# The value products of two attention steps issued together in the odd steps

**Trace summary.** The page is one execution under the profiler, slowest core; times in us unless marked ns, Lnnn a source line. Parts: engine busy times, 40 slices in busy tenths (PEclk is TensorE's granted clock), DMA queues, the critical chain, the costliest instruction groups (busy, mean ns, idle before and its releaser), DMA issues.

```text
span 764.7 us, 12596 instructions
## 1 busy us (share of the span) xinstructions
PE 672.2 (88%) x3616; PEld 337.7 (44%) x3616; DVE 498.5 (65%) x791; ACT 425.6 (56%) x842; POOL 238.4 (31%) x236
## 2 busy tenths in 40 slices
PE   3787659699999999999999999788669899999980
PEld 3675532133333333333333333433547677777750
DVE  5899888578888888888888886375267433232320
ACT  3665345467777777777777777455122234343430
POOL 8433232312434224430002221001744024444441
PEclk9999898899999999999999999899979999999995
DMA  8799769665677976787634500100795524545334
GB/s 268 275 241 361 138 228 167 101 97 104 177 163 145 212 185 188 163 164 140 92 57 69 101 1 2 55 0 9 269 427 189 155 51 86 86 80 86 59 45 125
DMA packets 80954, 106.36 MB, mean 139 GB/s; under 512 B 15616, under 2 KB 62890, under 8 KB 79949
## 3 DMA queue, kind: packets, MB, share of 16 engines
q1 hardware_dynamic: 70400, 78.04, 43.6%
q0 software_dynamic: 10512, 27.79, 14.0%
HBM read 62.10 MB, written 45.60 MB: 141 GB/s over the span
## 4 chain that ended last, share of the span: by engine, by line
PE 71%; issue 13%; DVE 5%; POOL 4%; DMA 3%; another core or an unknown queue 2%; SPq 1%; ACT 0%; POOLq 0%; DVEq 0%; ACTq 0%
PE psO L1450 16%; PE psS L1423 15%; PE psM L1405 12%; PE psH L1668 8%; PE psY L1694 4%; POOL parts L575 3%; PE psH L1624 2%; PE psH L1665 2%; PE psX L1518 1%; PE psH L1679 1%; PE psX L1656 1%; PE psY L1691 1%; PE psO L1493 1%; DMA acc<-ysb,zg 1%
## 5 line engine op out<-in xcount | busy, mean ns | idle before, releaser
L795 ACT ACTIVATE pr<-psS 128x512 f32<-128x512 f32 x488 | 266.6, 595 | 108.8 <-PE psS L1423 108.7
L1058 DVE TENSOR_REDUCE mneg<-psM 128x1 f32<-128x1024 f32 x240 | 282.6, 1220 | 68.1 <-PE psM L1405 68.0
L1423 PE MATMUL psS<-qst,kst 99*128 99x512 bf16 x488 | 154.3, 389 | 11.2 <-DMA qst<-msb 10.7
L1450 PE MATMUL psO<-pr,vt 128*32 128x512 f32 x1024 | 138.5, 613 | 0.0
L1405 PE MATMUL psM<-kst,qst 96*128 96x512 bf16 x480 | 128.0, 387 | 6.4 <-DVE mneg L1058 4.1
L1423 PEld LDWEIGHTS psS<-qst,kst 99*128 99x128 bf16 x488 | 40.0, 97 | 160.0 <-ACT pr L795 130.0
L705 POOL DMA_INDIRECT acc<-ysb,zg x39 | 60.2, 1542 | 100.6 <-DMA acc<-ysb,zg 54.7
L1294 DVE TENSOR_TENSOR rg<-psH,rs 128x256 f32<-128x256 f32 x39 | 16.6, 425 | 90.3 <-ACT rs L906 83.2
L1405 PEld LDWEIGHTS psM<-kst,qst 96*128 96x128 bf16 x480 | 46.3, 98 | 65.6 <-DVE mneg L1058 10.6
L561 POOL TENSOR_TENSOR msb<-mcp,none 16x128 bf16<-16x128 f32 x16 | 6.2, 389 | 209.8 <-ACT mcp L772 209.7
L1668 PE MATMUL psH<-wall,zgT 128*128 x234 | 65.0, 413 | 0.0
(11 more groups left out here) (240 smaller groups left out, 855.2 us busy)
## 6 DMA issues: line engine op xcount, KB each, us to landing
kst<-k_parts SPq DMA_DIRECT2D x96, 128.0 KB, 5.8
w_parts<-wraw POOLq DMA_DIRECT2D x14, 768.0 KB, 4.7
wall<-w_parts SPq DMA_DIRECT2D x7, 1536.0 KB
v_pad<-vst SPq DMA_DIRECT2D x16, 512.0 KB, 7.7
vt<-v_pad SPq DMA_DIRECT2D x16, 512.0 KB, 7.6
wraw<-wexp POOLq DMA_DIRECT2D x9, 768.0 KB, 6.3
k_parts<-parts SPq DMA_DIRECT2D x16, 384.0 KB, 5.8
qst<-q_parts SPq DMA_DIRECT2D x96, 64.0 KB, 5.6
```

What stands on the lines that cost most here:

```text
L795: nc.scalar.activation(pr[:, slot, j], score_bank(s, j), ACT.Exp, scale=SCALE).then_inc(e_done, 1)
L1058: V.tensor_reduce(mneg[:, parity, i:i + 1], psM[:, i % 2], X_AXIS, ALU.max, negate=True).then_inc(m_free, 1)
L1423: mm(score_bank(s, j), kst[:, slot, j, kt * P:(kt + 1) * P], qst[:, slot, j], start=True, stop=True).then_inc(s_full, 1)
L1450: last = mm(psO[j * VW:(j + 1) * VW, u % 2], vt[:, u, k, j * VW:(j + 1) * VW], pr[:, k % 4, j], start=(k == 0), stop=(k == KT - 1), skip_g ...
```

**Starting point.**

- time, median of 3 runs: 764.62 us (763.82 to 765.73)
- profiled execution, span: 764.7 us
- busy PE / DVE / ACT / POOL: 88% / 65% / 56% / 31%
- chain that ended last, PE's share: 71%
- of it value products, scores, maximum tiles: 16%, 15%, 12%
- granted clock, 200 to 300 us: 1.00
- PE busy, 200 to 300 us: 100.00 us
- DVE busy, 200 to 300 us: 82.48 us
- ACT busy, 200 to 300 us: 76.73 us

**Task.**

```python
q = split_heads(layernorm(x) @ Wq.T + bq, 16)
k = split_heads(ctx @ Wk.T + bk, 16)
v = split_heads(ctx @ Wv.T + bv, 16)
score = einsum('bhqd,bhkd->bhqk', q, k) / sqrt(16)
attn = softmax(score, axis=-1)
out = einsum('bhqk,bhkd->bhqd', attn, v)          # heads joined, then @ Wo.T + bo
x = x + tanh(g_xattn) * out_projected
# then x = x + tanh(g_ffn) * moe(layernorm(x)): one shared and 8 routed experts, top 2
```

**Patch.** The value products leave the even steps. In an odd step `k` those of `k - 1` and of `k` are issued one after the other, between the same two pairs of scores. The two waits that stood at the first value products of a unit move to the same place in step 1.

```diff
             def values(b, u, k):
 
                 n = 4 * b + u
-                if k == 0:
-
-                    pe.wait_ge(mt_copied, n + 1)
-                    pe.wait_ge(v_ld[u], 16 * (b + 1))
                 pe.wait_ge(e_done, 2 + 4 * (8 * n + k + 1))
                 for j in range(HG):
                     last = mm(psO[j * VW:(j + 1) * VW, u % 2], vt[:, u, k, j * VW:(j + 1) * VW], pr[:, k % 4, j],
@@
                     score(0)
                     score(1)
-                    values(b, u, k)
+                    if k == 1:
+
+                        pe.wait_ge(mt_copied, n + 1)
+                        pe.wait_ge(v_ld[u], 16 * (b + 1))
+                    if k % 2:
+                        values(b, u, k - 1)
+                        values(b, u, k)
                     score(2)
                     score(3)
                     for j, off, i in tiles:
```

**Outcome.** The kernel now needs 5.1% more time.

The changed kernel takes 805.34 us (median of 4 runs, 804.17 to 808.51) against 765.17 us for the kernel before in the same session: a ratio of 1.0508, 95% interval 1.0464 to 1.0552. The profiled execution spans 803.6 us, 38.9 us more than before.

A forecast was written before the change was run, and what follows sets the result against it. TensorE was taken to set the pace in attention: a pair of steps at 6.50 us against 5.77, less 0.08 for the seam, so 0.65 us over 57 pairs, 37 us, giving 802 us, range 791 to 813.

The forecast's parts named there:

- The uncovered wait: Even steps of attention: four scores in a row wait for two banks, 1.74 us ahead of the maximum tiles.
- The odd step: Odd steps of attention: 0.58 + 2.00 + 1.31 us, with ScalarE idle for about a microsecond it cannot use.
- The seam between two blocks of value products: Odd steps: two blocks of value products back to back may overlap, estimated to save 0.08 us a pair of steps.
- the switch from scores to value products: TensorE in attention: about 0.14 us (0.58 less 0.44), taken off the even step's 1.88 us.
- the step that failed: From step 114 on: scores have four banks, the wait is gone, and the last steps may give one or two microseconds back.

**Why the prediction held in the total and missed in the last units.**

The forecast was 802 us (791 to 813), slower, and 805.34 us were measured. The main cause of the slowdown is an uncovered wait for score banks: 0.90 us in every even step. About 0.35 us of it comes back in the pair of steps by other ways, which leaves 0.56 us a pair in the rows of the middle of attention, for 57 pairs. There are two banks for four score tiles, so the second pair of scores in a step waits for ScalarE to read the first pair. Value products between the pairs had covered this; the change takes them out of every second step. That the total came so close is in part luck: up to step 115 the change cost 35.3 us where 37 were forecast, and behind it 4.2 us where one or two were expected back.

**The uncovered wait.** The forecast took the even step at 2.61 us from the opening of attention, where four scores already followed each other without work between. It measured 2.65 us. Three runs show that this wait is the cause. With value products behind all four scores in every step, neither paired nor late, the kernel took 868.3 us: 0.86 us more in each step. With a bank for each score tile the wait was gone (four scores took 0.87 us instead of 1.78), and the paired order was then the faster one: 752.4 us against 763.9 with four banks and value products in every step (both with row maxima over half of the keys, to free the banks). From the first score of attention to a mark at the same place of all programs, behind step 115, pairing costs 35.5 us with two banks and saves 12.9 us with four. The difference, 48.4 us over 58 pairs, is 0.83 us a pair, close to what the wait costs in a step.

The Trainium skill, "PSUM — Partial Sum Buffer", section "Specifications (TRN2)", gives 8 banks of 512 float32 values for each partition. The kernel's buffers agree: 4 banks for the maxima, 2 for the scores, 2 for the value products. This is why the four-bank runs had to take two from the maxima.

**The odd step.** The forecast was that the doubled value products leave ScalarE idle for about a microsecond. It was 1.31 us. The step was put at 3.89 us, less what the two blocks of value products save at their seam, and took 3.69.

**The seam between two blocks of value products.** It was put at 0.08 us, with no row behind it: the trace of the kernel before shows no two blocks in a row. Sixteen products take 1.85 us from their start to the next score (333.26 to 335.11 in the changed kernel's timeline), against twice 1.00: 0.15 us. A further term was read too large. Before, the switch from scores to value products took 0.58 us, of which 0.05 was a remainder of the bank wait (0.53 once the odd step had a free bank). This made the odd step 0.05 us too long in the forecast. It also made the even step too short, as the switch was taken off there at 0.14 us and not 0.09. The two slips cancel, which is luck, and what is left is the seam: a pair lasts 6.34 us rather than the 6.42 of the forecast.

Against the kernel before this is 0.56 us a pair (6.34 less 5.78). The parts add up to nearly that: 0.90 us of wait, less 0.10 for the remainders that both steps had before, less the 0.25 that pairing saves where no wait is mixed in, is 0.55. The rows leave something out, as 35.3 us over 58 pairs are 0.61. A whole unit of four pairs takes 25.92 us instead of 23.52, or 0.60 a pair, mainly because two of its eight steps start behind a transpose, and these had no remainder of a wait before. And in step 114, where the maximum tiles end, TensorE idled 1.53 us for VectorE rather than 0.54, as the value products no longer fill that wait.

The Trainium skill, "TensorEngine Tiling (Array Packing)", section "Key Properties", states that changing the tiling mode drains TensorE. The traces fit this without proving it: in the rows of a pair the value products are the only ones on column tiles (128×32), and with four banks, where no wait is mixed in, one block of sixteen instead of two of eight saves 0.25 us a pair (5.67 less 5.42). No run changed the tiling alone, and the type changes at the same place (bf16 to f32).

**The last two units: the step that failed.** The forecast was that, with four banks from step 114 on, the last steps "may give one or two microseconds back". Behind step 115 they took 4.2 us more (64.3 us against 60.1). There the routing chain runs between the steps, TensorE often waits for VectorE, and no maximum tiles are left. The forecast had no term for this wait. The value products cover it too, and the change takes them out of the even steps, where they did so. The second round of router logits shows it, with the logits at full speed in both kernels. The kernel before:

```profile
520.06 1.09 PE L1529 MATMUL psX<-idn,zx 128*128 128x128 f32 x8
...
521.51 1.06 PE L1450 MATMUL psO<-pr,vt 128*32 128x512 f32 x8
...
523.15 0.62 PE L1542 MATMUL psO<-zT,gwH 128*8 128x512 f32 x2
...
525.08 1.07 PE L1450 MATMUL psO<-pr,vt 128*32 128x512 f32 x8
...
526.61 1.05 PE L1549 MATMUL psO<-idn,a_in 8*128 8x8 f32 x8
```

The changed kernel:

```profile
557.53 1.09 PE L1531 MATMUL psX<-idn,zx 128*128 128x128 f32 x8
...
560.63 0.63 PE L1544 MATMUL psO<-zT,gwH 128*8 128x512 f32 x2 [1.13 <-DVE zT L1130]
...
562.57 1.93 PE L1446 MATMUL psO<-pr,vt 128*32 128x512 f32 x16
...
564.96 1.05 PE L1551 MATMUL psO<-idn,a_in 8*128 8x8 f32 x8
```

From the first transposes to the logits both take 3.1 us, as VectorE's result comes no earlier: before, eight value products ran meanwhile, and in the changed kernel TensorE idles for 1.13 us. From the logits to the next transposes it is then 4.33 us instead of 3.46, as sixteen value products stand there and not eight. That is 0.87 us lost by value products that come too late to be cover.

In the first round the clock comes on top. In these stretches of the two traces, each around the first logits, TensorE does the same kind of work (per stretch: PE, PEld, DVE, ACT and POOL busy, granted clock, share and rate of transfers); the kernel before:

```profile
513.00:523.00 10.00, 8.96 (x46) 3.28 (x46) 2.56 (x6) 4.53 (x9) 0.00 (x0) 0.83 0.01 2
```

The changed kernel:

```profile
547.00:557.00 10.00, 7.37 (x30) 1.96 (x31) 2.58 (x6) 3.37 (x8) 0.00 (x0) 0.66 0.01 2
```

And the timeline of TensorE in the changed kernel within that stretch:

```profile
549.63 1.02 PE L1544 MATMUL psO<-zT,gwH 128*8 128x512 f32 x2 [3.67 <-DVE zT L1130]
...
551.31 1.05 PE L1544 MATMUL psO<-zT,gwH 128*8 128x512 f32 x2
...
553.17 2.91 PE L1446 MATMUL psO<-pr,vt 128*32 128x512 f32 x16
```

After 3.67 us of idle, three groups of logits took 1.02 to 1.05 us each (0.62 to 0.63 each in the second round) and the sixteen value products 2.91 us instead of 1.92. The granted clock was 0.66 on the mean of the stretch, so a good part of it ran at 1.2 rather than 2.4 GHz; before it was 0.83. From the logits to the transposes behind them the first round took 6.92 us against 5.03 before, and the third 4.69 against 2.48, with its logits slow again (1.01 to 1.05 us a group; before 0.62 to 0.63) behind 2.04 us of idle. Behind the third round 1.1 us come back. If the 0.87 us of the second round is the price of the lateness in each, about 2.6 us of the losses (1.89, 0.87 and 2.21 us) are lateness and about 2.4 us the lower clock. This is an estimate, as no run changed one without the other.

The loss goes with the order in all six traces, of one execution each. Between the same marks it is 64.3 us in the changed kernel and 62.5 with a bank for each score tile added to it. It is 59.0 to 60.7 us in the four kernels that have value products in every step there, one of them the changed kernel with its last two units alone put back (60.7). The times of that last kernel (804.15 us, 797.58 to 806.08, on a chip where the kernel before takes 769.49) don't prove it on their own.

**What to carry to other kernels.**

Work between two uses of a small set of banks is cover. Before moving it, work out what the engine waits for when it is gone. Here the second pair of scores starts 1.07 us after the first (336.42 to 337.49 in the timeline), of which the first pair fills 0.44. The second pair then takes 0.71 us instead of 0.44, as its banks come free at the pace of the exponentials. That is 0.63 and 0.27, the 0.90 us of the wait. Then look for every other wait that the same work covers: in the last units it was the one for VectorE's part of the routing. Grouping of like products does pay (0.25 us a pair of steps), but only where the banks allow the rest to run on; where a trace already has an instance of the new order, such as the opening of attention here, read the price from it.

**What the runs showed of the hardware.**

A wait is longer than its idle column. Of the 0.90 us by which the four scores of the even step grew, 0.42 us is shown as idle; 0.33 us lies in longer records (0.65 and 0.88 us for a pair instead of 0.60), and 0.16 us in an overlap of two records that is gone.

Two blocks of value products in a row are cheaper than apart by more than their seam. Start to start, sixteen take 1.85 us against 2.00, and a further switch from scores to value products and back falls away, together 0.25 us with four banks.
